# Side work of a selective-scan layer, re-timed over the slots of its steps

## The edit

Slot numbers of most side work change. The three ScalarE operations of a softplus, which stood in one slot, now stand in three successive slots, and so do the two row copies of `rows_copied` in two. The softplus sum comes eight slots after its matmul where it came seven. The choice of bank for z tiles, and for dt products of the fourth group, changes. The eight rank-score pieces are half as large as the four before. All operations and their operands stay.

```diff
-FL_SLOT = {4 * (h + 21) + 1 + m: (tp, m) for tp, h in HALVES for m in range(4)}
+FL_SLOT = {4 * (h + 20) + m: (tp, m) for tp, h in HALVES for m in range(8)}
-RT_SLOT = {4 * (h + 24) + 1: tp for tp, h in HALVES}
+RT_SLOT = {4 * (h + 24) + 3: tp for tp, h in HALVES}
-E1_SLOT, E2_SLOT, E3_SLOT = 4, (8, 9, 10, 11), 24
+E1_SLOT, E2_SLOT, E3_SLOT = 6, (10, 13, 16, 19), 28
-Z_SLOT = {36: 4, 37: 5, 74: 6, 75: 7, 78: 8, 79: 9, 83: 10, 84: 11, 198: 12, 199: 13, 202: 14, 203: 15,
-          248: 0, 249: 1, 252: 2, 253: 3}
-D_AT = ((28, 29, 33, 34), (93, 97, 101, 105), (166, 170, 174, 178), (214, 215, 218, 219))
+Z_SLOT = {46: 4, 51: 5, 58: 6, 65: 7, 72: 8, 75: 9, 79: 10, 84: 11, 187: 12, 196: 13, 198: 14, 201: 15,
+          238: 0, 249: 1, 252: 2, 255: 3}
+D_AT = ((32, 35, 38, 41), (90, 95, 100, 105), (167, 172, 177, 182), (206, 211, 217, 222))
-FOLD_AT = {4: 2, 5: 38, 6: 62, 7: 86}
+FOLD_AT = {4: 2, 5: 27, 6: 52, 7: 80}
-A_FL = {4 * (h + 23) + 2: tp for tp, h in HALVES}
+A_FL = {4 * (h + 23): tp for tp, h in HALVES}
-A_XM = {4 * (h + 25) + 3: tp for tp, h in HALVES}
+A_XM = {4 * (h + 26) + 1: tp for tp, h in HALVES}
-A_ZS = {3: 0, 67: 1, 78: 2, 82: 3, 99: 4, 131: 5, 223: 6, 233: 7}
+A_ZS = {3: 0, 24: 1, 67: 2, 82: 3, 100: 4, 111: 5, 225: 6, 235: 7}
-V_SUM = {slot + 7: gi for slot, gi in D_SLOT.items()}
-V_E2, V_NORM, A_NORM, V_SCALE = 16, 4 * 45, 4 * 45 + 2, 4 * 47
+V_SUM = {slot + 8: gi for slot, gi in D_SLOT.items()}
+V_E2, V_NORM, A_NORM, V_SCALE = 24, 4 * 45 + 2, 4 * 46, 4 * 47 + 2
...
-def dt_in_x(g, i):
-    return g == 1 or (g in (0, 3) and i % 2 == 1)
+def dt_in_x(gn, g, i):
+    return g == 1 or (i >= 2 if g == 3 and gn else g in (0, 3) and i % 2 == 1)
+def z_in_x(tile):
+    return tile in (1, 3, 5, 7, 9, 12, 14)
...
+            def softplus_part(gn, g, i, part):
+                bank, tmp, base = x_ps if dt_in_x(gn, g, i) else m_ps, sp_tmp[:, i % 2, :], 2 * (4 * gn + i)
+                if part == 0:
+                    act.wait_ge(dt_mm, 4 * gn + i + 1)
+                    ge(act, dt_done, 4 * gn + i - 1)
+                    nc.scalar.activation(tmp, bank[:, :], ACT.Abs).then_inc(sp_chain, 1)
+                elif part == 1:
+                    act.wait_ge(sp_chain, base + 1)
+                    nc.scalar.activation(tmp, tmp, ACT.Exp, scale=-1.0).then_inc(sp_chain, 1)
+                else:
+                    act.wait_ge(sp_chain, base + 2)
+                    nc.scalar.activation(tmp, tmp, ACT.Ln, bias=1.0).then_inc(sp_done, 1)
...
+            def rows_copied(bb, tp, half, tb):
+                if tb == 0:
+                    act.wait_ge(o_step, 32 * bb + 16 * tp + 8 * half + 8)
+                    ge(act, out_stored, 16 * (2 * bb + tp))
+                ins = nc.scalar.activation(res[:, tb, half * L:(half + 1) * L], f_ps[:, tb, :], ACT.Copy)
+                if tb == HB - 1:
+                    ins.then_inc(f_free, 1)
...
-                    if slot in A_O:
-                        rows_copied(bb, *A_O[slot])
+                    for tb in range(HB):
+                        if slot - tb in A_O:
+                            rows_copied(bb, *A_O[slot - tb], tb)
...
-                if slot in A_SP:
-                    g, i = A_SP[slot]
-                    if it.scan if g < 3 else it.ahead:
-                        softplus_parts(GROUPS * it.b + g + 1, g, i)
+                for part in range(3):
+                    if slot - part in A_SP:
+                        g, i = A_SP[slot - part]
+                        if it.scan if g < 3 else it.ahead:
+                            softplus_part(GROUPS * it.b + g + 1, g, i, part)
```

More of the change, by code:

```diff
@@ L32 @@
 T_SLOT = {4 * (h + 19) + j: (tp, j) for tp, h in HALVES for j in range(4)}
-FL_SLOT = {4 * (h + 21) + 1 + m: (tp, m) for tp, h in HALVES for m in range(4)}
+FL_SLOT = {4 * (h + 20) + m: (tp, m) for tp, h in HALVES for m in range(8)}
 W_SLOT = {4 * (h + 22) + 18 * half + 4 * k + m: (tp, half, k, m)
           for tp, h in HALVES for half in range(2) for k in range(4) for m in range(4)}
-RT_SLOT = {4 * (h + 24) + 1: tp for tp, h in HALVES}
+RT_SLOT = {4 * (h + 24) + 3: tp for tp, h in HALVES}
 LR_SLOT = {4 * (h + 26) + 18 * half: (tp, half) for tp, h in HALVES for half in range(2)}
-E1_SLOT, E2_SLOT, E3_SLOT = 4, (8, 9, 10, 11), 24
+E1_SLOT, E2_SLOT, E3_SLOT = 6, (10, 13, 16, 19), 28
 X_SLOT = {4 * (25 + c) + 3: c for c in range(16)}
 XP_SLOT = {4 * (29 + 2 * q) + m: (q, m) for q in range(8) for m in range(4)}
-BCT_SLOT = 4 * 47 + 3
-Z_SLOT = {36: 4, 37: 5, 74: 6, 75: 7, 78: 8, 79: 9, 83: 10, 84: 11, 198: 12, 199: 13, 202: 14, 203: 15,
-          248: 0, 249: 1, 252: 2, 253: 3}
-D_AT = ((28, 29, 33, 34), (93, 97, 101, 105), (166, 170, 174, 178), (214, 215, 218, 219))
+BCT_SLOT = 4 * 47 + 1
+Z_SLOT = {46: 4, 51: 5, 58: 6, 65: 7, 72: 8, 75: 9, 79: 10, 84: 11, 187: 12, 196: 13, 198: 14, 201: 15,
+          238: 0, 249: 1, 252: 2, 255: 3}
+D_AT = ((32, 35, 38, 41), (90, 95, 100, 105), (167, 172, 177, 182), (206, 211, 217, 222))
 D_SLOT = {slot: (g, i) for g in range(4) for i, slot in enumerate(D_AT[g])}
-Z_FIRST = {36: 0, 37: 1, 40: 2, 41: 3, 66: 4, 67: 5}
-FOLD_AT = {4: 2, 5: 38, 6: 62, 7: 86}
+Z_FIRST = {44: 0, 47: 1, 50: 2, 53: 3, 62: 4, 66: 5, 70: 6, 74: 7, 83: 8, 84: 9, 88: 10, 95: 11}
+FOLD_AT = {4: 2, 5: 27, 6: 52, 7: 80}
 FOLD_SLOT = {at + m: (c, m) for c, at in FOLD_AT.items() for m in range(16)}
-SUMS_SLOT = {106 + 16 * half + m: (half, m) for half in range(2) for m in range(8)}
-AG_SLOT = 138
+SUMS_SLOT = {98 + 16 * half + m: (half, m) for half in range(2) for m in range(8)}
+AG_SLOT = 128
 GATHER_AT = 40
@@ L57 @@
 A_RS = {4 * (h + 21) + 2: tp for tp, h in HALVES}
-A_FL = {4 * (h + 23) + 2: tp for tp, h in HALVES}
+A_FL = {4 * (h + 23): tp for tp, h in HALVES}
 A_EXP = {4 * (h + 24) + 1: tp for tp, h in HALVES}
-A_XM = {4 * (h + 25) + 3: tp for tp, h in HALVES}
+A_XM = {4 * (h + 26) + 1: tp for tp, h in HALVES}
 A_OUT = {4 * (h + 32): tp for tp, h in HALVES}
-A_ZS = {3: 0, 67: 1, 78: 2, 82: 3, 99: 4, 131: 5, 223: 6, 233: 7}
-A_ZS_FIRST = {48: 0, 54: 1, 78: 2, 82: 3, 99: 4, 131: 5, 223: 6, 233: 7}
+A_ZS = {3: 0, 24: 1, 67: 2, 82: 3, 100: 4, 111: 5, 225: 6, 235: 7}
+A_ZS_FIRST = {58: 0, 67: 1, 76: 2, 84: 3, 100: 4, 111: 5, 225: 6, 235: 7}
 A_TAP = {4 * (27 + c) + 1: c for c in range(16)}
@@ L130, in z_tiles @@
         if self.b == 0:
-            own = {slot: (b, tile) for slot, (b, tile) in own.items() if tile >= 6}
+            own = {slot: (b, tile) for slot, (b, tile) in own.items() if tile >= 12}
             own.update({slot: (0, tile) for slot, tile in Z_FIRST.items()})
@@ L147, in fills @@
             rows += [(slot, "x", ("FL", b - 1, tp)) for slot, (tp, m) in FL_SLOT.items() if m == 0]
-        rows += [(slot, "mx"[tile % 2], ("Z", bz, tile)) for slot, (bz, tile) in self.z_tiles().items()]
-        rows += [(slot, "mx"[dt_in_x(g, i)], ("D", 4 * b + g + 1, i)) for slot, (g, i) in D_SLOT.items()
+        rows += [(slot, "mx"[z_in_x(tile)], ("Z", bz, tile)) for slot, (bz, tile) in self.z_tiles().items()]
+        rows += [(slot, "mx"[dt_in_x(4 * b + g + 1, g, i)], ("D", 4 * b + g + 1, i)) for slot, (g, i) in D_SLOT.items()
                  if (self.scan if g < 3 else self.ahead)]
@@ L166, in orders @@
     rows += [("x", ("XP", 0)), ("m", ("B", 0))]
-    rows += [("mx"[dt_in_x(3, i)], ("D", 0, i)) for i in range(GT)]
+    rows += [("mx"[dt_in_x(0, 3, i)], ("D", 0, i)) for i in range(GT)]
     place = {("X", 0, c): c for c in range(16)}
@@ L760, in dt_raw @@
                     pe.wait_ge(dtw_loaded, 32 * (gn + 1))
-                if dt_in_x(g, i):
+                if dt_in_x(gn, g, i):
                     x_empty(("D", gn, i))
@@ L764, in dt_raw @@
                     m_empty(("D", gn, i))
-                bank = x_ps if dt_in_x(g, i) else m_ps
+                bank = x_ps if dt_in_x(gn, g, i) else m_ps
                 nc.tensor.matmul(bank[:, :], dtw_sb[:, i * P:(i + 1) * P], dtB[0:R + 1, :], start=True, stop=True) \
@@ L807, in rank_scores @@
                 if m == 0:
+                    pe.wait_ge(f_free, f_fill(bb, tp, F_T + 2))
+                    x_empty(("FL", bb, tp))
+                if m == 4:
                     pe.wait_ge(f_free, f_fill(bb, tp, F_W))
-                    x_empty(("FL", bb, tp))
-                tb = m // 2
-                for k in range(4 * (m % 2), 4 * (m % 2) + 4):
+                tb = m // 4
+                for k in range(2 * (m % 4), 2 * (m % 4) + 2):
                     mm = nc.tensor.matmul(x_ps[:, tb * LC:(tb + 1) * LC], h2nT[:, k, tb * P:(tb + 1) * P],
                                           ag_sb[:, k, :], start=(k == 0), stop=(k == KH - 1))
-                if m == 3:
+                if m == 7:
                     mm.then_inc(fl_mm, 1)
@@ L899, in z_rows @@
             def z_rows(bz, tile):
-                if tile % 2:
+                if z_in_x(tile):
                     x_empty(("Z", bz, tile))
@@ L1301, in fold_stored @@
```

(18 more changed lines are left out.)

## The computation

```python
proj = layernorm(h) @ in_proj_w              # x and z, 2048 channels each
xc   = silu(causal_conv4(x))
dt   = softplus(rmsnorm(xc @ Wx[:R]) @ dt_proj_w.T + dt_bias)
# per channel d and state n, over time t:
h[t] = exp(dt[t] * A[d, n]) * h[t-1] + dt[t] * B[t, n] * xc[t]
y    = (sum_n h[t, n] * C[t, n] + D * xc) * silu(z)
out  = y @ out_proj_w.T                      # then layernorm, dense rows, low-rank rows
```

## Baseline

| | before |
|---|---|
| median of three runs | 4687.5 us (4671.63 to 4695.83) |
| profiled execution, its own time | 4693.72 us |
| its span | 4691.9 us |
| VectorE busy | 4037.0 us (86%) |
| TensorE matmul busy | 3814.9 us (81%) |
| GpSimd busy | 3486.6 us (74%) |
| ScalarE busy | 2638.6 us (56%) |
| mean granted TensorE clock | 0.929 |

### Profiler output for the unedited kernel

How to read it: one execution, slowest core, us unless ns; L and a number is a source line. 1 busy time by engine, 2 the same in 40 slices (tenths; PEclk the granted TensorE clock), 3 DMA queues, 4 the chain that set the end, 5 groups by cost and what they waited for, 6 DMA issues and landing times.

```text
span 4691.9 us, 52919 instructions
## 1 busy us (share of the span) xinstructions
PE 3814.9 (81%) x15905; PEld 2194.5 (47%) x15905; DVE 4037.0 (86%) x4832; ACT 2638.6 (56%) x3902; POOL 3486.6 (74%) x2980
## 2 busy tenths in 40 slices
PE   8677668888888888888888887888788888878898
PEld 4434444454444544444444554445444444444444
DVE  2779998999999989999989999899989998999910
ACT  2556655665556655665556655566556656565500
POOL 0577788878887778877888788877788777889800
PEclk9889759999999989999899989999899998999999
DMA  4344234464445535454444535445444544545354
GB/s 169 107 139 137 84 102 144 155 194 135 156 149 167 172 120 163 149 184 145 135 156 151 186 125 168 149 160 170 132 156 153 181 137 135 171 154 166 119 167 149
DMA packets 368175, 702.74 MB, mean 150 GB/s; under 512 B 32290, under 2 KB 138930, under 8 KB 367763
## 3 DMA queue, kind: packets, MB, share of 16 engines
q1 hardware_dynamic: 226160, 434.79, 28.6%
q10 hardware_dynamic: 140194, 260.37, 17.7%
q0 software_dynamic: 1536, 4.20, 0.3%
HBM read 573.13 MB, written 126.10 MB: 149 GB/s over the span
## 4 chain that ended last, share of the span: by engine, by line
DVE 36%; PE 24%; issue 18%; POOL 13%; ACT 7%; DMA 0%; ACTq 0%; DVEq 0%; POOLq 0%; SPq 0%
DVE h_sb L1242 19%; POOL dBx L626 10%; DVE y_acc L1063 9%; PE hT_ps L740 5%; PE f_ps L791 4%; DVE cz L1126 3%; PE f_ps L825 3%; PE m_ps L890 2%; ACT dA_ps L1564 2%; PE f_ps L722 2%; POOL y_acc L559 1%; PE x_ps L890 1%; PE x_ps L812 1%; ACT sp_tmp L1310 1%; PE m_ps L766 1%
## 5 line engine op out<-in xcount | busy, mean ns | idle before, releaser
L626 POOL TENSOR_TENSOR dBx<-u_sb,b_row 128x512 f32<-128x512 f32 x2048 | 2569.4, 1274 | 656.7 <-DVE h_sb L1242 652.8
L1242 DVE TENSOR_TENSOR_SCAN h_sb<-dA_ps,dBx 128x512 f32<-128x512 f32 x2048 | 2448.6, 1211 | 152.3 <-ACT dA_ps L1564 119.0
L1564 ACT ACTIVATE dA_ps<-dt_sb,a_sb 128x512 f32<-128x512 f32 x2048 | 1406.6, 689 | 1215.1 <-DVE h_sb L1242 1193.7
L740 PE MATMUL hT_ps<-ident,h_sb 128*128 128x128 f32 x8192 | 1348.4, 293 | 594.2 <-DVE h_sb L1242 425.0
L740 PEld LDWEIGHTS hT_ps<-ident,h_sb 128*128 128x128 f32 x8192 | 1035.2, 151 | 1626.5 <-DVE h_sb L1242 726.4
L1063 DVE SCALAR_TENSOR_TENSOR y_acc<-hT_ps,c_now,y_acc 128x512 f32<-128x512 f32 x1472 | 1073.9, 730 | 131.5 <-PE hT_ps L740 125.9
L791 PE MATMUL f_ps<-w_ring,y_ring 128*128 128x512 f32 x2048 | 1062.8, 611 | 0.0
L559 POOL TENSOR_TENSOR y_acc<-y_acc,y_part 128x512 f32<-128x512 f32 x448 | 573.0, 1279 | 101.4 <-ACT y_part L1388 100.3
L825 PE MATMUL f_ps<-w_ring,h2nT 128*128 128x512 f32 x1024 | 536.0, 616 | 24.4 <-DVE res L1115 24.4
L890 PE MATMUL m_ps<-lowT,m_ring 128*128 128x512 f32 x704 | 376.6, 662 | 86.9 <-DVE cz L1129 51.6
L791 PEld LDWEIGHTS f_ps<-w_ring,y_ring 128*128 128x128 f32 x2048 | 331.2, 198 | 61.2 <-issue 61.2
(11 more groups left out here) (171 smaller groups left out, 2924.1 us busy)
## 6 DMA issues: line engine op xcount, KB each, us to landing
b_row<-b_rows ACTq DMA_DIRECT2D x512, 256.0 KB, 3.6
w_ring<-w_o SPq DMA_DIRECT2D x256, 512.0 KB, 4.2
y_ring<-y_spill SPq DMA_DIRECT2D x256, 256.0 KB, 4.7
w_ring<-w_f SPq DMA_DIRECT2D x128, 512.0 KB, 4.2
m_ring<-m_in SPq DMA_DIRECT2D x256, 128.0 KB, 3.8
u_sb<-xc_spill SPq DMA_DIRECT2D x32, 1024.0 KB, 7.4
silu_z_spill<-z_st ACTq DMA_DIRECT2D x64, 512.0 KB, 3.4
xcg<-xc_spill SPq DMA_DIRECT2D x32, 1024.0 KB, 7.8
```

Of the source, the lines that this page charges most:

```text
L626: nc.gpsimd.tensor_tensor(dBx[:, (4 * S + i) % NX, :], u_sb[:, g % 2, i, :], b_row[:, s % 4, :], ALU.mult) \
L740: mm = nc.tensor.transpose(hT_ps[:, tb % 2, i * P:(i + 1) * P], h_sb[:, s % 2, i, tb * P:(tb + 1) * P], ident[:, :])
L1242: nc.vector.tensor_tensor_scan(h_sb[:, s % 2, i, :], dA_ps[:, i % 2, :], dBx[:, (4 * S + i) % NX, :], 0.0, ALU.mult, ALU.add).then_inc(sca ...
L1564: nc.scalar.activation(dA_ps[:, i % 2, :], dt_sb[:, g % 2, i, :], ACT.Exp, scale=a_sb[:, 4 * g + i, n:n + 1]).then_inc(exp_done, 1)
```

## Timing with the edit

Faster: a run takes 2.5% less time than it did.

| | after |
|---|---|
| median of four runs | 4576.4 us (4565.91 to 4580.29) |
| ratio to the kernel before (4688.7 us in the same runs) | 0.9746, 95% interval 0.9726 to 0.9767 |
| profiled execution, its own time | 4575.16 us |
| its span | 4573.4 us |
| mean granted TensorE clock | 0.945 |

The change makes the kernel 2.5% faster, 112 us. The head of the page after, and the waits of VectorE from 160 to 4485 us in the same columns as the earlier trace rows.

What follows compares the result with a forecast made beforehand. VectorE was taken to set the pace, busy 499.05 of 541.00 us per middle batch, with only about 42 us idle to win; 9 us per batch over eight batches, 72 us, gave 4617 us, range 4550 to 4690.

Steps and rivals of the forecast that it cites:

- 9 us per batch: Whole batch of the middle: 5 us around the first group, 3 us around the fourth, the rest at four row copies.
- No busy time goes: VectorE in the middle: no operation is removed, so only its idle time, about 42 us per batch, can be won.
- The first softplus group: Around the first group: decay factors between softplus operations and z projection moved from slot 36 to 46 win 5 us per batch.
- The fourth group: Around the fourth group: spreading dt products that stood in adjacent slots wins 3 us per batch.
- The row copies: Four row copies per batch: a decay factor between the two copies wins 0.5 us at each, half reaching VectorE.
- The forecast's example: Timeline at a first softplus group: three softplus operations and a double row copy between two decay factors; VectorE sits 1.09 us.
- New places of the other side work should leave about this sum: Other moved side work: its new slots leave the 72 us won over eight batches about unchanged.
- The way to the other side: 128 dt products: banks given back later stop TensorE one slot more, 135 us lost, near 4750 us; slower by over 0.5%: 0.10.

## Afterwards

### Why the direction was right and the sum too small

The main cause of the outcome: ScalarE no longer holds up the scans while it works through a softplus. VectorE's wait for decay factors fell from 119.0 to 57.3 us, 61.7 of the 118.5 us that the profiled span lost. With the three softplus operations put back into one slot, and nothing else, the kernel took 4664.9 us against 4581.8 us for the changed kernel on the same chip. That is 83 of the 115 us that the change gained there, and the wait rose from 56.1 to 142.5 us.

The split needs the new slots just as much. Put into the kernel before, with the row copies split too, it brought that wait down to 56.0 us as well, and yet the kernel gained only 39 us (4657.0 against 4695.5): VectorE was busy 11.4 us longer, and waited 8.2 us longer for transposed states and 9.4 us longer for GpSimd's products. The new slots without the splits gained 34 us. Together they gained 112. What else fell in the changed kernel is VectorE's busy time, by 29.3 us, and its waits for transposed states, by 24.0 us before accumulations and 17.2 before scans.

The forecast was 4617 us (72 us won; 72 off the 4687.5 us of the three runs is 4615.5). Measured were 4576.4 us, 112 won. That it came this near is in part luck. It took 9 us per batch, eight times. A middle batch, from its first scan to the next batch's, went from 545.7 to 527.7 us, so it won 18, twice as much; but the first two batches and the last two won only 5 to 13 us each. The two errors worked against each other. Point by point:

- "No busy time goes", and that only idle time can be won, was the step that failed outright. VectorE's busy time fell by 29.3 us, from 4037.0 to 4007.7. Three multiplications per batch in the norm of dt, B and C, with both operands in SBUF, had run beside GpSimd products and waited for them: 1663 ns for the wide one and 1020 ns for the two narrow ones before, 421 and 223 ns after. Over eight batches that is 22.7 of the 29.3 us; the rest was not traced. With only the norm put back by two slots the kernel took 4611.9 us, 36 us more, and busy time rose by 24.2 us. The forecast read busy time as work; here a part of it was waiting inside an instruction, which the profile counts as busy.

- The first softplus group was put at 5 us per batch. Slots 32 to 47 went from 37.15 to 29.29 us, so 7.9. The mechanism named was right, a z projection waiting for the bank of a softplus sum, with decay factors held up beside it: with the first and fourth group's dt products, the two z tiles and the low-rank transposes put back, the stretch took 35.4 us again. The split has a share too: with the softplus whole in the new slots it took 31.9.

- The fourth group was put at 3 us, for its dt products spread from adjacent slots. The stretch (slots 208 to 231) fell by 6.2 us, from 53.86 to 47.66, but not for that reason: with those dt products put back it stayed at 47.97. Whole softplus operations brought it to 52.14, whole row copies to 50.56, and the mask's transposition put back by two slots, on top of the old dt places, to 49.81, with TensorE waiting 5.6 us per batch at the mask's bank instead of 0.5.

- The row copies were put at 0.5 us each, half of it reaching VectorE, 1 us per batch. Whole row copies alone cost 48 us, 6 us per batch. In a middle batch 2.9 us of that is at the four copies, 2.6 us in two stretches far from them, where TensorE's clock was lower, as told below, and 2.9 us in slots 208 to 231, at a granted clock of 0.83 in place of 0.93 in the fourth batch. The forecast's example did not show the copies' cost: it has them among what stood before the scan that waited 1.09 us, at 1878.03 us of the kernel before. That scan waited for this decay factor, which ended at 1878.00, and the two copies came behind it, from 1877.94 on:

```profile
1877.33 0.67 ACT L1564 ACTIVATE dA_ps<-dt_sb,a_sb 128x512 f32<-128x512 f32 x1
```

- "New places of the other side work should leave about this sum" did not hold place by place. Slots 48 to 63, 64 to 95 and 192 to 207 became longer by 0.9, 2.1 and 1.8 us per batch, slots 0 to 31 shorter by 3.6. With the first and fourth group's dt products, two z tiles and the low-rank transposes put back, slots 0 to 31 lost 3.0 of the 3.6 again.

- The way to the other side, banks given back a slot later that stop TensorE at each of the 128 dt products for 135 us, did not come. TensorE's wait for a softplus sum at dt products was 45.6 us before (36.9 and 8.7 for the two banks) and 25.9 after (13.0 and 12.9). That the dt products stand further apart does not explain it: with the splits alone in the old slots it was 32.8, and with the first and fourth group's dt products back at their old, closer slots and still split it was 17.3.

Open in part is why the prices do not add. Undoing the softplus split costs 83 us, the row copies 48, both 85. The traces show one reason: a part of the price is paid far from the edit, where TensorE's clock is lower, and paid once. Slots 8 to 15 hold neither softplus nor row copies, and the same instructions there take about 15.4 or 13.7 us. The changed kernel has both in one run, three middle batches of each; here is one batch of each (window, length, busy PE, PEld, DVE, ACT, POOL, granted clock, DMA share, GB/s):

```profile
1771.51:1786.94 15.43, 14.24 (x60) 8.47 (x60) 13.18 (x16) 7.76 (x12) 13.68 (x11) 0.89 0.54 186
2298.91:2312.65 13.74, 12.78 (x60) 7.56 (x60) 13.07 (x16) 7.77 (x12) 13.19 (x11) 1.00 0.67 232
```

The long form stands in five of the six middle batches with the row copies whole, in five with the softplus whole, in six with both, and in five with only the norm moved. Slots 128 to 135, as free of both, go from 22.85 us to 24.45, 24.71 and 24.70 with the copies, the softplus and both whole. These two places, 2.6 us per batch, make up at most 21 us of the 46 between the sum of the prices, 131, and 85. What puts the clock down in one batch and not in the next was not shown, and no run held it fixed.

### What to carry to other kernels

Where an engine feeds the critical one from two buffers, look at the side work that stands in its order between two feeds, and not only at its total: here three operations of about 0.6 us in one place, 128 times, cost 83 us more than the same three in successive places. Here the split and the new slots, 39 and 34 us alone, were worth 112 together, so a trial of one part alone says little of what it is worth in the whole. The price of an edit need not lie where the edit is: compare all stretches, with the granted clock of each. And a busy time may hide a wait: when an instruction's mean is several times that of a like one, look at what runs beside it.

### What the runs showed of the hardware

- **An SBUF multiplication of VectorE waits for GpSimd's.** A multiplication of two SBUF operands (128x256, FP32) took 421 ns with GpSimd idle and 3508 ns in the mean beside a row of GpSimd products of about 1.27 us. In five of eight batches it took 4.51 or 4.52 us: it began beside one product and ended only after three more that followed back to back. Scans and accumulations, which read one operand from PSUM, kept their means of 1213 and 732 ns, although GpSimd's products run beside them all through. The Trainium skill, "SBUF — State Buffer", section "Who interferes with whom", says that a VectorE instruction with two SBUF inputs contends with a GpSimd instruction that reads SBUF, and that one with a single SBUF input, outside the two-port modes, does not; the trace agrees.

- **TensorE's clock fell after it had stood, though not each time.** In the kernel before, TensorE stood 2.90 us at the z projection of the first softplus group, and the projection then took 3.43 us; four like matmuls took 1.98 us a little later, and the same projection 1.88 us in the changed kernel. The windows of the kernel before, from ahead of the stop to the quick projection (window, length, busy PE, PEld, DVE, ACT, POOL, granted clock, DMA share, GB/s):

```profile
1872.00:1877.00 5.00, 4.50 (x18) 2.12 (x16) 4.94 (x6) 3.79 (x7) 4.11 (x4) 1.00 0.05 17
1877.00:1880.50 3.50, 0.65 (x4) 0.41 (x4) 2.47 (x4) 3.50 (x7) 2.44 (x2) 0.94 0.81 230
1880.50:1884.00 3.50, 3.45 (x6) 1.58 (x7) 1.13 (x1) 0.27 (x1) 2.55 (x3) 0.57 0.20 70
1884.00:1888.00 4.00, 2.56 (x11) 1.32 (x10) 2.48 (x3) 1.30 (x3) 0.92 (x1) 1.00 0.00 0
```

  So this stop of TensorE was paid twice, in the wait and in the matmuls behind it. With the mask's transposition put back by two slots, and the dt products with it, TensorE stood 5.57 us up to 2268.19 us; the clock was 0.50 from 2266 to 2270 us and 0.76 from 2270 to 2275. But the same stop need not bring the clock down. In the changed kernel TensorE stood 2.25 us at the start of the slots 8 to 15 in both batches shown above, and the clock of the stretch was 0.89 in one and 1.00 in the other:

```profile
1771.65 0.74 PE L745 MATMUL hT_ps<-ident,h_sb 128*128 128x128 f32 x4 [2.25 <-DVE h_sb L1249]
2299.05 0.66 PE L745 MATMUL hT_ps<-ident,h_sb 128*128 128x128 f32 x4 [2.25 <-DVE h_sb L1249]
```

  The records hold two levels only, 2.4 and 1.2 GHz, so an estimate of the time at the lower one is twice the missing share of the mean clock: 2 x 0.071 x 4691.9 = 666 us before and 2 x 0.055 x 4573.4 = 503 us after.
